# A two-layer graph block: 13 tiles summed by dense blocks and 12 by gathers instead of 12 and 13, the dense tile first, and shorter records in the join

## Chip, cores and metric

The kernel runs on one core of a Trainium2 chip. The metric is the device time of one execution in microseconds (us); lower is better.

## What is computed

There are 3125 nodes with 128 features and 50000 drawn edges plus 3125 self edges, sorted by destination. Two layers follow each other, each with a residual and a layer norm.

```python
deg = segment_sum(ones, dst);  deg_inv = where(deg > 0, 1 / max(deg, 1), 0)
mean = lambda h: segment_sum(h[src], dst) * deg_inv[:, None]
h = relu(x @ W_self1 + mean(x) @ W_neigh1 + b1)
h = h @ W_self2 + mean(h) @ W_neigh2 + b2
x = layernorm(x + h)
for r in range(3):                       # relation type of each edge
    t = x[src] @ W[r].T
    if r == 1: t = t * ((edge_weight + 1) * 0.5)[:, None]
    msgs += t * (edge_type == r)[:, None]
out = segment_sum(msgs, dst) + x
out = relu((out - running_mean) * rsqrt(running_var + 1e-5) * gamma + beta)
x = layernorm(x + out)
```

## The kernel before

The nodes are cut into 25 tiles of 125 (TILES = 25). Each engine has its own program, written out by hand; semaphores order the engines against each other, and within an engine the order of the code is the order of the work. An edge belongs to a destination tile and to a source tile; all edges of one pair of tiles form a bucket, and there are 26 buckets (KEYS = 26: 25 sources and one for the self edges) for a destination tile. The stages, in order of time:

- Reading: the edge list is loaded, checked, and every edge gets its bucket and its rank in the bucket (VectorE, with prefix sums on TensorE).
- Join, lines 967 to 984 (VectorE), 1417 to 1426 (TensorE) and 659 to 663 (ScalarE): for each destination tile VectorE makes a one-hot of the ranks (`rank_hot`, 2304 elements, L971) and a record per edge (`record`, 1872 elements, L977) with four fields: source place, destination place with the type in it, and the weight in two parts (FIELDS = 4). TensorE joins them with 18 products, and ScalarE copies the result into `buckets`. After the last tile SyncE saves `buckets` to DRAM (`slots_dram`), for the last stage; then VectorE takes the type out of the destination place in place (L1009 to L1011), for which it waits until the save is over (L1007).
- Adjacency, lines 1012 to 1018 (VectorE) and 1429 to 1449 (TensorE): each tile has two halves of 14 and 12 buckets (SPLIT). For each half VectorE makes the one-hots of the source places and those of the destination places (`tile_hot`, one instruction each, L1000, 1792 or 1536 elements), TensorE multiplies them, and ScalarE copies counts of edges into `adj`. The half's buffer is single: VectorE waits on `first_used` or `self_ready` before it writes the next tile's half.
- First and second convolution with the adjacency (L1459, L1501), the first layer norm, and the product with the three W (L1512), whose rows go to `y_table` in DRAM.
- Last layer, with two ways to sum a tile's messages. In a *gathered* tile GpSimd issues 18 indirect transfers of rows of `y_table` into one of two buffers (`gather`, L601); VectorE makes 18 weighted destination one-hots (`destinations`, L1151), and TensorE sums with 18 products (`gathered`, L1580). In a *dense* tile VectorE makes five planes of one-hots for each half from the saved records (`one_hots_between`, L1132 to L1144, six instructions of 1792 or 1536 elements a half); TensorE builds from them a small adjacency block for each of the 26 buckets (`build`, L1542 to L1544) in one of three banks, ScalarE copies it (`keep_blocks`), and TensorE uses it (`use`, L1556 to L1558). At the end of a dense tile ScalarE and VectorE take the sums out (`copy_sums`, `join_sums`, L1170), and TensorE multiplies them by W (`dense_out`, L1526).

In the last layer the even tiles (13) are gathered and the odd ones (12) dense. TensorE does dense(0), gathered(0), dense(1), gathered(1), and so on to gathered(12); `dense_out` of a dense tile lies inside the next dense tile. ScalarE copies the indices of a gather (`feed`) when the gathered tile two before it is done. VectorE normalises tiles in pairs of one gathered and the next dense tile (`norm_in`, `norm_out`, lines 1174 to 1219), the last tile alone, and SyncE stores each pair (L512), then the last tile (L514).

## Time and profile before

| | us |
|---|---|
| median of 3 runs | 819.58 |
| lowest and highest of them | 815.75 and 819.79 |
| the profiled execution's own time | 818.74 |
| its span, first to last instruction | 817.0 |
| busy in it: TensorE, VectorE, ScalarE, GpSimd | 619.5, 600.0, 351.4, 284.2 |

The span is what the trace covers; 1.74 us of the profiled execution's time lie outside it. The stages of the span are the join from about 92 to 152 us, the adjacency from 159 to 257, the two convolutions to 465, and the last layer from about 479 to the end. In the rows below TensorE is PE (its weight loads PEld), VectorE DVE, ScalarE ACT, GpSimd POOL and SyncE SP (SPq: its queue). A time is the start from the beginning of the span, then the duration; the brackets at a row's end give how long the engine had been idle before it and what ended that.

### The profile page before, as it was taken

The page shows a single profiled execution, that of the slowest core. Times are in us where ns is not written, and L with a number is a line of the kernel's source. Part 1 is how long each engine was busy: PE and PEld are TensorE (multiplying, and loading weights), DVE is VectorE, ACT ScalarE, POOL GpSimd, SP SyncE. Part 2 cuts the span into 40 slices and gives each one's busy share as a digit, 9 for nine tenths or more (in the row PEclk, how much of TensorE's full clock was granted, in tenths as well). Part 3 has the DMA queues.
Part 4 walks back from the last instruction along what each step waited for, and adds up shares of the span by engine and source line. Part 5 has one row for each costly group of instructions (what it writes and reads, how often), then busy time and mean ns, then how long its engine had stood idle before and what let it go on. Part 6 is the DMA issues. An engine that isn't in the chain of part 4 may idle for free.

```text
span 817.0 us, 18716 instructions
## 1 busy us (share of the span) xinstructions
PE 619.5 (76%) x5603; PEld 566.4 (69%) x5603; DVE 600.0 (73%) x1382; ACT 351.4 (43%) x1189; POOL 284.2 (35%) x295
## 2 busy tenths in 40 slices
PE   0053266566658999999999963999889988989953
PEld 0031255465557999998999753998889988988843
DVE  4899899799995566665666697387976877787641
ACT  4100011288885233233333452566557655657520
POOL 3442000000000000000000048777777777777772
PEclk9996566566776999999999987999999999999985
DMA  4400000000000000000113311112111111211120
GB/s 100 57 6 3 35 0 0 33 0 0 0 0 1 2 1 0 0 2 10 38 54 97 95 54 42 53 53 56 52 56 50 51 54 52 58 53 47 55 64 25
DMA packets 36883, 28.75 MB, mean 35 GB/s; under 512 B 14376, under 2 KB 32603, under 8 KB 36843
## 3 DMA queue, kind: packets, MB, share of 16 engines
q0 software_dynamic: 8512, 15.84, 7.0%
q1 hardware_dynamic: 23579, 12.08, 5.3%
q10 hardware_dynamic: 4752, 0.33, 0.5%
q8 instruction: 20, 0.33, 0.2%
q14 instruction: 20, 0.16, 0.1%
HBM read 20.48 MB, written 7.76 MB: 35 GB/s over the span
## 4 chain that ended last, share of the span: by engine, by line
PE 31%; POOL 30%; DVE 16%; issue 15%; DMA 2%; ACT 2%; SPq 1%; DVEq 1%; ACTq 0%; POOLq 0%; PEldq 0%
POOL big L601 30%; PE ps L1459 9%; PE ps L1501 8%; PE ps L1444 4%; DVE pairs L1000 4%; DVE big L971 2%; DVE big L977 2%; PE ps L1512 2%; PE ps L1482 1%; PE ps L1483 1%; DVE big L914 1%; ACT big L639 1%; ACT big L652 1%; PE ps L1580 1%; DMA y_table<-features 1%
## 5 line engine op out<-in xcount | busy, mean ns | idle before, releaser
L652 ACT ACTIVATE big<-ps 125x125 f32<-125x125 f32 (+4 forms) x811 | 251.8, 374 | 80.2 <-PE ps L1444 22.9
L601 POOL DMA_INDIRECT big<-y_table,big x234 | 252.3, 1078 | 83.4 <-issue 82.8
L548 POOL IOTA big<- 128x256 f16 (+4 forms) x6 | 4.7, 797 | 395.9 <-PE ps L1501 395.5
L1558 PE MATMUL ps<-big,x_sb 125*128 125x125 f32 x600 | 116.3, 276 | 0.0
L652 ACT ACTIVATE slots<-ps 128x104 f32 (+2 forms) x75 | 22.4, 298 | 179.7 <-PE ps L1424 116.6
L1000 DVE TENSOR_TENSOR pairs<-slots 128x1792 bf16<-128x1792 f16 (+1 forms) x100 | 95.0, 1017 | 6.2 <-PE ps L1444 3.8
L1580 PE MATMUL ps<-big 128*125 128x128 f32 x468 | 63.6, 301 | 42.6 <-DMA big<-y_table,big 42.6
L1444 PE MATMUL ps<-pairs 128*128 128x125 bf16 x625 | 64.2, 276 | 39.5 <-DVE pairs L1000 21.3
L1558 PEld LDWEIGHTS ps<-big,x_sb 125*128 125x128 f32 x600 | 90.6, 191 | 3.6
L1580 PEld LDWEIGHTS ps<-big 128*125 128x125 f32 x468 | 61.6, 214 | 44.1 <-issue 36.2
L1542 PE MATMUL ps<-big 128*128 128x250 f16 x312 | 86.8, 282 | 6.7 <-DVE big L1144 6.7
L1556 PE MATMUL ps<-big 125*128 125x250 f16 x312 | 85.1, 273 | 4.2 <-ACT big L652 4.2
L1444 PEld LDWEIGHTS ps<-pairs 128*128 128x128 bf16 x625 | 52.8, 125 | 47.1 <-ACT big L652 28.4
L1557 PE MATMUL ps<-big 125*128 125x250 f16 x312 | 84.1, 270 | 0.0
L1459 PE MATMUL ps<-features,big 125*125 125x257 f16 x625 | 75.4, 277 | 1.1 <-ACT big L652 1.1
L1501 PEld LDWEIGHTS ps<-pairs,big 125*125 (+1 forms) x625 | 69.7, 136 | 9.0 <-issue 3.9
L1459 PEld LDWEIGHTS ps<-features,big 125*125 (+1 forms) x625 | 72.6, 139 | 3.4 <-ACT big L652 1.1
L1501 PE MATMUL ps<-pairs,big 125*125 125x256 f16 x625 | 72.2, 273 | 1.9 <-DVE pairs L1057 1.9
L1151 DVE TENSOR_SCALAR big<-big 128x125 f32<-128x125 f32 x234 | 71.8, 365 | 0.0
L1544 PE MATMUL ps<-big 128*128 128x125 f16 x312 | 69.4, 222 | 0.0
L1543 PE MATMUL ps<-big 128*128 128x125 f16 x312 | 69.0, 221 | 0.0
L1424 PE MATMUL ps<-big 128*128 128x104 f16 x450 | 39.8, 271 | 31.4 <-DVE big L977 31.4
(222 smaller groups left out, 1040.4 us busy)
## 6 DMA issues: line engine op xcount, KB each, us to landing
y_table<-features SPq DMA_DIRECT2D x25, 187.5 KB
big<-y_table,big POOLq DMA_INDIRECT x234
x_sb<-in_x SPq DMA_DIRECT2D x1, 1562.5 KB
out<-big SPq DMA_DIRECT2D x12, 125.0 KB
slots_dram<-slots SPq DMA_DIRECT2D x1, 650.0 KB, 3.0
big<-slots_dram SPq DMA_DIRECT2D x1, 650.0 KB, 7.4
scales_dram<-big SPq DMA_DIRECT2D x2, 225.0 KB, 2.8
big<-scales_dram SPq DMA_DIRECT2D x1, 450.0 KB, 4.9
```

The source lines that it names most:

```text
L601: pool.indirect_dma_start(out=feat_t[:, u, j * F:(j + 1) * F], out_offset=None, in_=y_table, in_offset=bass.IndirectOffsetOnAxis(ap=idx_t[ ...
L652: copy = lambda o, a: nc.scalar.activation(o, a, ACT.Copy)
L1000: return V.tensor_tensor(both_hot[h][:, f, :].rearrange("p (g n c) -> p g n c", n=PLACES, c=2), every_place(place_iota, w // 2), by_place( ...
L1151: made = V.tensor_scalar(dst_t[:, u, j * P:(j + 1) * P], place_f, scales_in[:, one(c)], scales_in[:, one(c + COLS)], ALU.is_equal, ALU.mult)
L1444: last = mm(ps[:, g * BANK + n * P:g * BANK + (n + 1) * P], s_hot[:, b // 2, :, b % 2], d_hot[:, b // 2, 0:P, b % 2], start=True, stop=True)
L1459: last = mm(conv_bank(k, 0, 2 * F + 1)[0:P, :], adj[:, one(t), b * P:(b + 1) * P].rearrange("p a n -> p (a n)"), xhl[:, b, 0:2 * F + 1], s ...
L1501: last = mm(conv_bank(k, 0, 2 * F)[0:P, :], adj[:, one(t), b * P:(b + 1) * P].rearrange("p a n -> p (a n)"), ghl[:, b, :], start=(b == 0), ...
L1542: mm(ps[:, o:o + 2 * P], hot(0), pair, start=True, stop=True)
L1556: mm(ps[:, HIGH:HIGH + 2 * P], high, a02[:, at, :], start=first, stop=last)
L1557: mm(ps[:, LOWER:LOWER + 2 * P], lower_part, a02[:, at, :], start=first, stop=last)
L1558: mm(ps[:, FULL:FULL + P], x1_self[:, u, :] if last else x_sb[:, b, :], a1[:, at, :], start=first, stop=last).then_inc(block_used, 1)
L1580: last = mm(ps[0:P, GATHERED:GATHERED + F], dst_t[:, u, j * P:(j + 1) * P], feat_t[:, u, j * F:(j + 1) * F], start=(j == 0), stop=(j == J ...
```

## The change

*Last layer.* The even tiles (13) are now dense and the odd ones (12) gathered. TensorE does dense(0), dense(1), gathered(0), dense(2), gathered(1), and so on to dense(12), `dense_out(12)` and gathered(11). GpSimd's last gather is gone. VectorE normalises dense tile 0 alone and then pairs of a gathered tile and the next dense one; SyncE stores in the same grouping.

*Join.* Of the four fields only the dense tiles need the weights, since only they read the saved records. For the odd tiles the record has two fields (936 elements), for the even ones two halves of two fields (two instructions). The loop runs in trips of four tiles with four buffers (SORTED), 6 trips and the last tile by itself. GpSimd clears `buckets` first, and ScalarE copies three pieces for a tile instead of one: the record, and the source places of each half into a new buffer `hot_places`, side by side with room for the destination places.

*Adjacency.* VectorE takes the type out into new buffers (`places_less_type`), first for 24 tiles and, after the one-hots of tile 0, for the last tile, so it no longer waits for the save to DRAM; that wait moves ahead of the first convolution. The one-hots of a half, source and destination places together, are one instruction (3584 or 3072 elements).

The diff, cut to what matters (renamed indices in ScalarE's `copy_sums` and `roots` and in VectorE's `norm_in` and `norm_out` are left out; there, m stands for the pair, and m = 0 is dense tile 0 alone):

```diff
+        def fields_of(k):
+
+            return 2 if k % 2 else FIELDS
...
+                sp.wait_ge(out_ready, 1)
+                sp.dma_start(nodes[:, 0, :], result[:, 0, :]).then_inc(out_stored[0], 16)
                 with sp.Fori(0, PAIRS) as q:
-                    sp.wait_ge(out_ready, q * 2 + 2)
-                    sp.dma_start(nodes[:, bass.ds(q * 2, 2), :], result[:, bass.ds(q * 2, 2), :]).then_inc(out_stored[0], 16)
-                sp.wait_ge(out_ready, TILES)
-                sp.dma_start(nodes[:, TILES - 1, :], result[:, TILES - 1, :]).then_inc(out_stored[0], 16)
+                    sp.wait_ge(out_ready, q * 2 + 3)
+                    sp.dma_start(nodes[:, bass.ds(q * 2 + 1, 2), :], result[:, bass.ds(q * 2 + 1, 2), :]).then_inc(out_stored[0], 16)
...
             iota(rank_iota, [[1, RANKS], [0, 2]]).then_inc(ident_made, 1)
+            nc.gpsimd.memset(buckets, 0.0).then_inc(buckets_cleared, 1)
             iota(place_iota, [[1, PLACES], [0, 2]], base=1).then_inc(ident_made, 1)
...
-                gather(PAIRS, 0, False)
...
+                def keep_sorted(t, k):
+                    width = fields_of(k) * KEYS
+                    act.wait_ge(sorted_out, t + (SLOTS + 1))
+                    copy(buckets[:, one(t), 0:width],
+                         ps[:, k * BANK:k * BANK + width].rearrange("p (a f) -> p a f", a=1))
+                    for h, w in enumerate(SPLIT):
+                        kept = copy(hot_places[:, one(t), h * 2 * SPLIT[0]:h * 2 * SPLIT[0] + w],
+                                    ps[:, k * BANK + h * SPLIT[0]:k * BANK + h * SPLIT[0] + w].rearrange(
+                                        "p (a f) -> p a f", a=1))
+                    kept.then_inc(sorted_kept, 1)
...
+                    copy(idx_t[:, u, :], rows_in[:, bass.ds(q * (2 * J) + J, J)]).then_inc(idx_ready, 1)
...
+                def make_record(t, k):
+                    dve.wait_ge(sorted_out, t + (SLOTS + 1 - SORTED))
...
+                    for half, values in enumerate((places_of, weights_of)[0:fields_of(k) // 2]):
+                        made = V.tensor_tensor(
+                            record[:, k, half * HALF_RECORD:(half + 1) * HALF_RECORD].rearrange(
+                                "p (a f g) -> p a f g", a=JP, f=2).rearrange("p a f (b c) -> p (a f) b c", c=2),
...
+                                [ROWS, JP, 2, KEYS, 2]),
+                            ALU.mult)
+                    made.then_inc(rank_hot_ready, 1)
+
+                with dve.Fori(0, SORT_TRIPS) as i:
+                    for k in range(SORTED):
+                        make_record(i * SORTED + k, k)
+                make_record(TILES - 1, 0)
...
-                dve.wait_ge(sorted_kept, nth(DTRIPS + 1, SLOTS - 1))
...
+                def tile_hot(t, h):
+
+                    w, at = SPLIT[h], 2 * h * SPLIT[0]
                     return V.tensor_tensor(
-                        both_hot[h][:, f, :].rearrange("p (g n c) -> p g n c", n=PLACES, c=2), every_place(place_iota, w // 2),
-                        by_place(buckets[:, one(t), at:at + w], w // 2), ALU.is_equal)
-
+                        both_hot[h].rearrange("p f (g n c) -> p (f g) n c", n=PLACES, c=2), every_place(place_iota, w),
+                        by_place(hot_places[:, one(t), at:at + 2 * w], w), ALU.is_equal).then_inc(hots_ready[h], 1)
+
+                def places_less_type(a, b):
+
+                    dve.wait_ge(sorted_kept, SLOTS + b)
+                    source = buckets[:, a:b, KEYS:2 * KEYS]
+                    step(V.tensor_scalar(type_part[:, a:b, :], source, TYPE_STEP + 0.5, -float(TYPE_STEP), ALU.is_gt, ALU.mult))
+                    step(V.tensor_tensor(less_type[:, a:b, :], source, type_part[:, a:b, :], ALU.add))
+                    step(V.tensor_scalar(type_part[:, a:b, :], less_type[:, a:b, :], TYPE_STEP + 0.5, -float(TYPE_STEP),
+                                         ALU.is_gt, ALU.mult))
+                    for h, w in enumerate(SPLIT):
+                        keys = slice(h * SPLIT[0], h * SPLIT[0] + w)
+                        made = V.tensor_tensor(hot_places[:, a:b, 2 * h * SPLIT[0] + w:2 * h * SPLIT[0] + 2 * w],
+                                               less_type[:, a:b, keys], type_part[:, a:b, keys], ALU.add)
+                    step(made)
+
+                places_less_type(0, TILES - 1)
                 for h in range(2):
-                    tile_hot(0, h, 0)
-
-                dve.wait_ge(slots_saved, 16)
-                dst_place = buckets[:, :, KEYS:2 * KEYS]
-                for r in range(2):
-                    step(V.tensor_scalar(type_part, dst_place, TYPE_STEP + 0.5, -float(TYPE_STEP), ALU.is_gt, ALU.mult))
-                    step(V.tensor_tensor(dst_place, dst_place, type_part, ALU.add))
-                for h in range(2):
-                    tile_hot(0, h, 1).then_inc(hots_ready[h], 1)
+                    tile_hot(0, h)
+                places_less_type(TILES - 1, TILES)
                 with dve.Fori(1, TILES) as t:
                     for h in range(2):
                         dve.wait_ge((first_used, self_ready)[h], t + 1)
-                        tile_hot(t, h, 0)
-                        tile_hot(t, h, 1).then_inc(hots_ready[h], 1)
+                        tile_hot(t, h)
...
+                dve.wait_ge(slots_saved, 16)
...
+                def dense_step(d, u):
+
+                    join_sums(d - 1)
+                    if not (isinstance(d, int) and d < 3):
+                        dve.wait_ge(tile_done, d - 2)
+                    one_hots_between(d, 1, False, lambda part: destinations(d - 1, u, part))
+                    norm_in(d - 1, 0)
+                    if isinstance(d, int) and d == PAIRS:
+                        for part in range(5):
+                            norm_in(d - 1, part + 1)
+                    else:
+                        one_hots_between(d + 1, 0, False, lambda part: norm_in(d - 1, part + 1))
+                    norm_out(d - 1)
...
+                dense_step(1, 0)
+                dense_step(2, 1)
...
+                        dense_step(i * 2 + (u + 1), u)
+                dense_step(PAIRS - 1, 0)
+                dense_step(PAIRS, 1)
+                join_sums(PAIRS)
+                dve.wait_ge(out_ready, 2 * PAIRS - 1)
                 for part in range(6):
-                    destinations(PAIRS, 0, part)
...
+                norm_out(PAIRS)
...
                 dense(0, 0, True)
+                dense(1, 1)
                 gathered(0, 0, 0, True)
-                dense(1, 1)
-                gathered(1, 1, 0)
                 with pe.Fori(1, PAIRS // 2) as i:
-                    for u in range(2):
-                        dense(i * 2 + u, u)
-                        gathered(i * 2 + u, u, i)
-                dense_out(PAIRS - 1)
-                gathered(PAIRS, 0, PAIRS // 2)
+                    dense(i * 2, 0)
+                    gathered(i * 2 - 1, 1, i - 1)
+                    dense(i * 2 + 1, 1)
+                    gathered(i * 2, 0, i)
+                dense(PAIRS, 0)
+                dense_out(PAIRS)
+                gathered(PAIRS - 1, 1, PAIRS // 2 - 1)
```

On TensorE, where the first gathered tile of the last layer stands before (`L1580` is a gathered tile, `L1542` to `L1544` are a dense tile's builds, `L1556` to `L1558` its uses):

```order
L1556 MATMUL ps<-big 128x250
L1557 MATMUL ps<-big 128x250
L1558 MATMUL ps<-big 128x125
L1580 MATMUL ps<-big 125x128 x18
L1542 MATMUL ps<-big 128x250
L1543 MATMUL ps<-big 128x125
L1544 MATMUL ps<-big 128x125
```

The same place of the change, at the end of dense(0); its lines 1579 to 1581 are the builds and 1593 to 1595 the uses:

```order
L1593 MATMUL ps<-big 128x250
L1594 MATMUL ps<-big 128x250
L1595 MATMUL ps<-big 128x125
L1579 MATMUL ps<-big 128x250
L1580 MATMUL ps<-big 128x125
L1581 MATMUL ps<-big 128x125
```

The 18 products of gathered(0) no longer stand between dense(0) and dense(1); they come behind dense(1).

On TensorE at the end of the program, before (`L1526` is `dense_out`):

```order
L1557 MATMUL ps<-big 128x250
L1558 MATMUL ps<-big 128x125
L1580 MATMUL ps<-big 125x128 x18
L1589 REGISTER_ALU
L1589 COMPARE_AND_BRANCH
L1526 MATMUL ps<-features,big 125x128 x3
L1580 MATMUL ps<-big 125x128 x18
```

and of the change (`L1563` is `dense_out`, `L1617` a gathered tile):

```order
L1593 MATMUL ps<-big 128x250
L1594 MATMUL ps<-big 128x250
L1595 MATMUL ps<-big 128x125
L1563 MATMUL ps<-features,big 125x128 x3
L1617 MATMUL ps<-big 125x128 x18
```

Before, two gathered tiles follow the last dense one; now one does, and the last `dense_out` stands ahead of it.

On VectorE at the end of the join and the start of the adjacency, before (`L1000` is a one-hot, `L1010` and `L1011` take the type out):

```order
L977 TENSOR_TENSOR big<-big 128x1872
L967 REGISTER_ALU
L967 COMPARE_AND_BRANCH
L1000 TENSOR_TENSOR pairs<-slots 128x1792
L1000 TENSOR_TENSOR pairs<-slots 128x1536
L1010 TENSOR_SCALAR pairs<-slots 128x650
L1011 TENSOR_TENSOR slots<-slots,pairs 128x25x26
L1010 TENSOR_SCALAR pairs<-slots 128x650
L1011 TENSOR_TENSOR slots<-slots,pairs 128x25x26
L1000 TENSOR_TENSOR pairs<-slots 128x1792
L1000 TENSOR_TENSOR pairs<-slots 128x1536
```

and of the change (`L991` is the rank one-hot, `L998` a half of a record, `L1026` a one-hot, `L1034` to `L1040` take the type out):

```order
L991 TENSOR_TENSOR big<-big 128x2304
L998 TENSOR_TENSOR big<-big 128x936 x2
L1034 TENSOR_SCALAR slots<-slots 128x624
L1035 TENSOR_TENSOR slots<-slots 128x624
L1036 TENSOR_SCALAR slots<-slots 128x624
L1040 TENSOR_TENSOR slots<-slots 128x24x14
L1040 TENSOR_TENSOR slots<-slots 128x24x12
L1026 TENSOR_TENSOR pairs<-slots 128x3584
L1026 TENSOR_TENSOR pairs<-slots 128x3072
L1034 TENSOR_SCALAR slots<-slots 128x26
...
```

Five instructions for 24 tiles now stand ahead of the first one-hots, and five small ones for the last tile behind them; the one-hots are two instead of four.

## Rows read from the trace of the kernel before

**Rows 1.** Busy time of each engine (and its instructions) in a stretch of the last layer

```profile
core 0: us, PE busy (x) PEld busy (x) DVE busy (x) ACT busy (x) POOL busy (x), PEclk, DMA share, GB/s
...
557.80:657.60 99.80, 91.82 (x897) 86.27 (x897) 77.65 (x176) 60.06 (x228) 77.85 (x73) 0.98 0.19 54
```

**Rows 2.** Costliest groups: line, engine, operation, shapes, count; busy us, mean ns; idle before

```profile
L601 POOL DMA_INDIRECT big<-y_table,big x234 | 252.3, 1078 | 83.4 <-issue 82.8 <-ACT big L652 0.6
...
L915 DVE TENSOR_TENSOR big<-big 128x11700 f16<-128x11700 f16 x1 | 6.3, 6252 | 0.0
```

**Rows 3.** Timeline of the join: start, duration, engine, line, operation

```profile
97.04 1.35 DVE L971 TENSOR_TENSOR big<-big 128x2304 f16<-128x2304 f16 x1
...
97.18 1.74 PE L1424 MATMUL ps<-big 128*128 128x104 f16 x18 [0.57 <-DVE big L977]
98.31 1.12 DVE L977 TENSOR_TENSOR big<-big 128x1872 f16 x1
99.07 0.26 ACT L652 ACTIVATE slots<-ps 128x104 f32 x1 [2.05 <-PE ps L1424]
99.36 1.35 DVE L971 TENSOR_TENSOR big<-big 128x2304 f16<-128x2304 f16 x1
```

**Rows 4.** Timeline from the last record to the second tile's one-hots

```profile
149.19 1.12 DVE L977 TENSOR_TENSOR big<-big 128x1872 f16 x1
...
155.54 0.49 DVE L1010 TENSOR_SCALAR pairs<-slots 128x650 f16<-128x650 f16 x1 [0.94 <-DMA slots_dram<-slots]
...
158.89 2.80 PE L1444 MATMUL ps<-pairs 128*128 128x125 bf16 x25 [6.78 <-DVE pairs L1000]
...
160.69 3.83 DVE L1000 TENSOR_TENSOR pairs<-slots 128x1792 bf16<-128x1792 f16 x4 [1.07 <-PE ps L1444]
```

**Rows 5.** Timeline of the adjacency, VectorE and TensorE

```profile
176.80 15.05 DVE L1000 TENSOR_TENSOR pairs<-slots 128x1792 bf16<-128x1792 f16 x16 [0.20 <-PE ps L1444]
...
200.10 3.83 DVE L1000 TENSOR_TENSOR pairs<-slots 128x1792 bf16<-128x1792 f16 x4 [0.20 <-PE ps L1444]
...
202.33 2.99 PE L1444 MATMUL ps<-pairs 128*128 128x125 bf16 x25 [1.02 <-ACT big L652]
...
204.13 6.70 DVE L1000 TENSOR_TENSOR pairs<-slots 128x1792 bf16<-128x1792 f16 x7 [0.20 <-PE ps L1444]
```

**Rows 6.** TensorE's busy time and granted clock (1.00 is 2.4 GHz), same stage

```profile
178.90:182.90 4.00, 1.91 (x29) 1.00 0.00 0
...
198.90:202.90 4.00, 2.97 (x29) 0.50 0.00 0
```

**Rows 7.** Timeline of GpSimd's indirect transfers in the last layer

```profile
492.29 1.70 POOL L601 DMA_INDIRECT big<-y_table,big  x1 [0.30 <-issue]
...
508.51 0.94 POOL L601 DMA_INDIRECT big<-y_table,big  x1 [0.30 <-issue]
...
801.76 0.94 POOL L601 DMA_INDIRECT big<-y_table,big  x1 [0.30 <-issue]
```

**Rows 8.** Timeline of the last layer: a sum's join, gathered tiles, a dense_out

```profile
497.95 0.42 DVE L1170 SCALAR_TENSOR_TENSOR big<-ps,big 128x250 f32<-128x250 f32 x1 [2.78 <-ACT big L743]
...
509.89 5.67 PE L1580 MATMUL ps<-big 128*125 128x128 f32 x36 [12.56 <-DMA big<-y_table,big]
...
557.82 4.23 PE L1580 MATMUL ps<-big 128*125 128x128 f32 x36 [0.89 <-DMA big<-y_table,big]
...
582.99 4.20 PE L1580 MATMUL ps<-big 128*125 128x128 f32 x36 [2.18 <-DMA big<-y_table,big]
...
787.11 0.92 PE L1526 MATMUL ps<-features,big 128*125 128x128 f32 x6 [1.19 <-DVE big L1170]
```

**Rows 9.** Timeline of the end: the last pair's norm, then the last tile's

```profile
788.07 0.29 DVE L1187 TENSOR_TENSOR big<-ps,x_sb 125x128 f32<-125x128 f32 x1 [0.81 <-PE ps L1526]
...
791.28 0.60 DVE L1217 TENSOR_SCALAR big<-big,mv,rstd 125x128 f32<-125x128 f32 x2
...
804.35 6.88 PE L1580 MATMUL ps<-big 128*125 128x128 f32 x36 [16.32 <-DMA big<-y_table,big]
...
814.21 0.31 SPq L514 DMA_DIRECT2D out<-big  x1
```

213 lines of the change are left out of this document (94 added, 119 removed).

## The prediction

> **What bounds the kernel now.** I read the busy time by stretches first, then the costliest groups, then the timeline of each stage that the change touches. In the last layer two engines are nearly full: over 99.8 us TensorE is busy for 91.8 us and GpSimd for 77.9 us, in 73 transfers [rows 1]. GpSimd's gaps are all "issue": 82.8 of its 83.4 idle us are the 0.30 us behind each transfer and one wait at the start [rows 2, 7]. So it never waits for a buffer or an index; it is the engine that sets the pace. TensorE does wait, and for the transfers: 0.89 and 2.18 us in front of two gathered tiles, 12.56 us in front of the first, 16.32 us in front of the last [rows 8, 9]. The reader is to see that the last layer is GpSimd's 234 transfers end to end, with the last tile's products and norm behind them, and that TensorE stands idle at both ends of it.
>
> In the join and the adjacency VectorE sets the pace. In the join its instructions follow each other without idle time, while TensorE waits 0.57 us in each tile [rows 3]. In the adjacency there are two regimes. At a granted clock of 0.50 (1.2 GHz) VectorE waits 0.20 us for TensorE once a tile, and a tile takes 204.13 - 200.10 = 4.03 us; at 1.00 (2.4 GHz) VectorE runs 16 one-hots in 15.05 us without a pause, 3.74 us for a tile's four [rows 5, 6].
>
> **Last layer: what GpSimd saves.** A transfer alone takes 0.94 us plus 0.30 us; beside back-to-back one-hots on VectorE it took 1.70 us [rows 7]. Taking 0.945 us as the time alone, 234 of them make 221.1 us of the 252.3 us measured [rows 2], so VectorE's work lengthened them by 31.2 us in all, 2.6 us for each of 12 dense tiles. The change takes 18 transfers away (18 x 1.248 = 22.5 us) and adds a dense tile (2.6 us). GpSimd ended at 802.70 us [rows 7]; it should end at 782.8 us on the old time axis.
>
> On this lengthening the Trainium skill, "SBUF — State Buffer", section "Who interferes with whom", says that a VectorE instruction with two SBUF inputs and a GpSimd instruction that reads SBUF exclude each other for the whole instruction. By that rule the extra dense tile could hold transfers up for as long as its 12 one-hots last; the rows give about a quarter of that, and a rival below takes the full price.
>
> **Last layer: does TensorE keep up?** Dense(0) ended at 509.89 - 12.56 = 497.33 us. From one gathered tile's end (557.82 + 4.23) to the next one's start less its wait (582.99 - 2.18) a dense tile takes 18.76 us [rows 8]. Now dense(1) follows at once. Its first use needs the sums of dense(0) taken out, and that ended at 497.95 + 0.42 = 498.37 us [rows 8], 1.04 us after dense(0); three builds cover 0.7 us of it, estimated as three of 27 parts of a dense tile. So TensorE is ready for gathered(0) at 516.5 us, later than its data (509.89). From there a pair takes 18.76 + 4.2 = 22.96 us on TensorE against 18 x 1.248 + 2.6 = 25.1 us on GpSimd (from 557.82 to 582.99, two tiles that waited for data, it is 25.17). The delay of 6.6 us is made good after three or four tiles, and from there the data set the pace again. GpSimd doesn't stall either: gathered(0) frees its buffer at about 521 us, some 9 us before the second gather ends. VectorE's 77.65 us in four pairs [rows 1] are 19.4 us each, under both.
>
> **Last layer: the end.** The last gather holds the one-hots of only half a dense tile, so it takes 22.5 + 1.3 = 23.8 us. Data of gathered(10) are there at 782.8 + 1.65 - 23.8 = 760.7 us, where 1.65 us is the step from GpSimd's end (802.70) to the products (804.35) [rows 9]. Then: gathered(10) 4.2, dense(12) 18.76, taking out its sums 1.04, `dense_out` 0.92 [rows 8], gathered(11) 4.2; that is 789.8 us. Gathered(11)'s own data came at 784.4 us, so TensorE, not GpSimd, makes the last 5 us. The tail now norms two tiles. Before, one tile needed 814.21 - 811.23 = 2.98 us from the products' end (804.35 + 6.88) to the store; two need one more addition (0.33) and, by the pair before, 791.88 - 788.07 = 3.81 us [rows 9], with 0.14 us of hand-over 4.28 us. The store's 817.0 - 814.21 = 2.79 us I leave as it is, though it carries two tiles; 0.3 us more would not matter. The last layer ends at 796.9 us instead of 817.0: **-20.1 us**. Of this, 2.7 us come from the last products running behind busy work (4.2 us) and not after 16 us of idleness (6.88 us). Bounds: no lengthening by the new dense tile gives 2.6 us more; if gathered(10) and gathered(11) both cost 6.88 us, 5.4 us less.
>
> **Join.** VectorE's step is 98.31 - 97.04 = 1.27 us for the rank one-hot and 1.05 us for the record, 58.0 us for 25 tiles [rows 3]. The largest instruction of this kind ran 11700 elements in 6.25 us [rows 2], 0.534 ns each; with 1872 elements in 1.05 us that leaves 0.05 us fixed. A half record of 936 elements is then 0.55 us: 13 even tiles of 2.37 us and 12 odd ones of 1.82 us are 52.7 us, **-5.3 us**. Bounds: half of 1.05 us, or 0.60 us (a little above the 0.49 us of 650 elements [rows 4]), give -6.3 and -3.5. TensorE's 1.74 us fits even into 1.82, with four buffers; ScalarE's three copies, at 0.26 us each at most, are hidden too [rows 3]. GpSimd's clearing lies far ahead of the join, where GpSimd has nothing else to do.
>
> **From join to adjacency.** Let T be 149.19 + 1.05 = 150.24 us, the last record's step. TensorE's first product came at 158.89 and VectorE went on to the second tile at 160.69 [rows 4], T + 10.45, since the save held up the type instructions until 155.54. Now the type of 24 tiles needs their copies: tile 23's record was ready 2.37 us before T, less 1.74 and 0.78 leaves a wait of about 0.2. Three instructions of 624 elements at 0.51 us and two of 336 and 288 at about 0.3 us make 2.15; the merged one-hots (3584 x 0.534 ns + 0.05 = 1.96, and 1.69) end at T + 6.0; five tiny ones, 0.17 us each, at T + 6.85. So the second tile starts 3.6 us earlier: **-3.6 us**. Bounds: nothing lost in steps, -4.5; tiny ones at 0.49 us, -2.0.
>
> **Adjacency.** Two one-hots in one save the fixed 0.05 us: in the slow regime one such saving lies on the loop of VectorE and TensorE, in the fast one two. With 24 tiles, three quarters of them slow, that is 18 x 0.05 + 6 x 0.10 = **-1.5 us**. Bounds: none and -2.4; should the clock stay at 0.50 throughout, +1.7 (6 x 0.29).
>
> Sum: 817.0 - 20.1 - 5.3 - 3.6 - 1.5 = 786.5 us of span; with the 1.74 us outside 788.2 us. The profiled execution took 818.74 us, 0.84 us under the median of three; I put the time at **788.5 us**.
>
> **Rivals.**
> 1. *The join gains are lost* (chance 0.10). If the halves or the strided reads of `hot_places` run slower, the 10.4 us of the three early terms vanish: 799 us. For it: no row shows these shapes. Against it: VectorE's cost per element is the same from 1872 to 11700 elements [rows 2, 3].
> 2. *Exclusive one-hots* (0.06). If each of the 12 added one-hots holds a transfer for its whole length, the new dense tile costs 3 x 3.74 = 11.2 us and not 2.6 us: 797 us. For it: 1.70 against 0.94 us. Against it: the mean over the layer. This is the rule named above, at its full price.
> 3. *The fast clock holds in the adjacency* (0.10). The granted clock stays at 1.00, and 18 slow tiles fall from 3.98 to 3.64 us: 6.1 us less, 782 us. For it: it was at 1.00 for stretches. Against it: it fell back to 0.50 each time, and the merged one-hots change little in what TensorE does [rows 5, 6].
> 4. *Slower than before* (0.04). TensorE now does two dense tiles on end at the start of the last layer; if the granted clock fell to 0.50 there, as it does in the adjacency [rows 6], pairs would pass from 22.96 towards 46 us. The point is where 516.5 + 11 x pair + 2 + 11.3 reaches 827.4 (817.0 plus the 10.4 saved earlier): a pair of 27.1 us, about 18% of the time at the lower clock. Beyond it the kernel is slower, at a third of the time by over 20 us. Against it: over four pairs before it was 0.98 [rows 1].
> 5. *In between* (0.07): pairs of 25 to 27 us, or both shortfalls, end between 800 and 815 us; three parts in seven of that at no more than 0.5% gained.
>
> The forecast itself has 0.63, with its own range from 783 to 794 us by the bounds above. The range that leaves out two in ten takes in rivals 1 to 3: 778 to 802 us. A measurement of this kernel tells about 0.5%, 4.1 us, from no change. Faster: 0.63 + 0.10 + 0.06 + 0.10 + 0.04 = 0.93; same 0.03; slower 0.04.
>
> **What would show it.** Right: 216 transfers whose idle time is all "issue", ending 30 us earlier; TensorE without the 12.56 us hole after dense(0), waiting for data from about the fourth gathered tile; one `dense_out` straight ahead of the last gathered tile; odd join tiles with a step near 1.82 us; VectorE in the adjacency within 7 us of the last record. Wrong: GpSimd waiting on an index or a buffer; dense tiles well above 18.8 us; one-hots of 3584 elements above 2.1 us; an adjacency clock of 0.50 throughout.

## The result, and the profile after

| | before | changed |
|---|---|---|
| median, us | 818.68 (815.75 to 819.79, 4 runs) | 792.58 (791.53 to 794.14, 4 runs) |
| profiled execution: its time, its span | 818.74, 817.0 | 793.02, 791.3 |

The ratio is 0.9689, with a 95% interval from 0.9666 to 0.9711. The kernel is 26 us faster; the forecast was 30 us, 788.5 us. The span is 4.8 us longer than forecast, and the rows below show where. Lines are those of the changed kernel: the transfers of a gather L612, the one-hots of the last layer L1166 to L1178, the destinations L1185, the norm L1220 to L1257, `dense_out` L1563, the gathered products L1617.

**Join and adjacency**, VectorE's timeline of the changed kernel (answers to [rows 3 to 5]):

```profile
92.61 1.36 DVE L991 TENSOR_TENSOR big<-big 128x2304 f16<-128x2304 f16 x1 [0.37 <-DVE big L987]
...
95.00 1.35 DVE L991 TENSOR_TENSOR big<-big 128x2304 f16<-128x2304 f16 x1
96.27 0.64 DVE L998 TENSOR_TENSOR big<-big 128x936 f16 x1
96.82 1.35 DVE L991 TENSOR_TENSOR big<-big 128x2304 f16<-128x2304 f16 x1
...
144.92 0.63 DVE L998 TENSOR_TENSOR big<-big 128x936 f16<-128x936 f16 x1
145.47 0.31 DVE L1034 TENSOR_SCALAR slots<-slots 128x624 f16<-128x624 f16 x1
...
152.11 3.69 DVE L1026 TENSOR_TENSOR pairs<-slots 128x3584 bf16<-128x3584 f16 x2 [0.34 <-DVE slots L1040]
156.09 10.90 DVE L1026 TENSOR_TENSOR pairs<-slots 128x3584 bf16<-128x3584 f16 x6 [0.29 <-PE ps L1481]
...
171.24 3.69 DVE L1026 TENSOR_TENSOR pairs<-slots 128x3584 bf16<-128x3584 f16 x2 [0.28 <-PE ps L1481]
175.21 2.02 DVE L1026 TENSOR_TENSOR pairs<-slots 128x3584 bf16<-128x3584 f16 x1 [0.28 <-PE ps L1481]
```

An even tile steps in 95.00 - 92.61 = 2.39 us, an odd one in 96.82 - 95.00 = 1.82. The last record's step ends at T = 145.47 instead of 150.24, and the second tile's one-hots come at T + 6.64. A slow tile of the adjacency takes 175.21 - 171.24 = 3.97 us (4.03 before), a fast one 10.90 / 3 = 3.63 (3.74). The stage ends with the first product of the first convolution, at 246.35 (257.01 before).

**Last layer, TensorE** (timeline; answers to [rows 8, 9]; of the first three gathered tiles the rows hold only the first products; the last row is SyncE's store of the last two tiles):

```profile
505.50 0.60 PE L1617 MATMUL ps<-big 128*125 128x128 f32 x4
...
529.07 0.70 PE L1617 MATMUL ps<-big 128*125 128x128 f32 x4 [0.72 <-DMA big<-y_table,big]
...
554.29 0.48 PE L1617 MATMUL ps<-big 128*125 128x128 f32 x2 [2.25 <-DMA big<-y_table,big]
...
753.36 5.88 PE L1617 MATMUL ps<-big 128*125 128x128 f32 x36 [1.96 <-DMA big<-y_table,big]
...
778.88 0.92 PE L1563 MATMUL ps<-features,big 128*125 128x128 f32 x6 [1.09 <-DVE big L1204]
779.63 4.13 PE L1617 MATMUL ps<-big 128*125 128x128 f32 x36
...
788.16 0.27 SPq L524 DMA_DIRECT2D out<-big  x1
```

TensorE's first product of the layer is at 466.60 (477.54 before). Its hole of 12.56 us behind dense(0) is gone, and gathered(0) starts without a wait; from gathered(1) on most gathered tiles wait for their rows again.

**Last layer, GpSimd.** The group of its transfers (idle time: in front of them), then the windows row of the same stretch as [rows 1], and single transfers of the timeline with VectorE's instructions beside them:

```profile
L612 POOL DMA_INDIRECT big<-y_table,big x216 | 242.9, 1124 | 77.1 <-issue 76.8 <-ACT big L662 0.3
```

```profile
557.80:657.60 99.80, 92.01 (x901) 86.48 (x900) 76.42 (x173) 60.01 (x228) 77.86 (x73) 0.98 0.18 52
```

```profile
467.67 4.90 POOL L612 DMA_INDIRECT big<-y_table,big  x1 [11.62 <-issue]
...
479.32 1.69 POOL L612 DMA_INDIRECT big<-y_table,big  x1 [0.30 <-issue]
480.12 1.09 DVE L1173 TENSOR_TENSOR big<-big 128x1792 f16<-128x1792 f16 x1
481.12 1.09 DVE L1175 TENSOR_TENSOR big<-big 128x1792 f16<-128x1792 f16 x1
481.32 1.70 POOL L612 DMA_INDIRECT big<-y_table,big  x1 [0.30 <-issue]
...
497.36 1.08 DVE L1166 TENSOR_TENSOR big<-big 128x1792 f16<-128x1792 f16 x1
498.36 0.28 DVE L1230 TENSOR_TENSOR big<-big 125x128 f32<-125x128 f32 x1
498.57 1.09 DVE L1168 TENSOR_TENSOR big<-big 128x1792 f16<-128x1792 f16 x1
...
497.61 5.27 POOL L612 DMA_INDIRECT big<-y_table,big  x1 [0.30 <-issue]
```

GpSimd still waits for little but the issue (76.8 of its 77.1 idle us), and its pace between the waiting gathered tiles is the old one: 77.86 us in 73 transfers against [rows 1]. But two transfers took 4.90 and 5.27 us, where the longest of a dense tile before took 1.82. Beside the first, VectorE ran dense(0)'s second half from 466.37 to 471.66: six one-hots of 1536 elements, a new one every 0.87 us, with no destinations between them any more, since no gathered tile lies ahead. Beside the second it ran the first half of dense tile 2, where the norm operations between the one-hots are those of tile 0 alone: 128 elements and 0.20 us, not two tiles' 256 and 0.33.

What one-hots cost a gather is the sum of its 18 transfers less 18 x 0.945 us. By tile that was 6.60, 0.29, 2.71, 2.61, ... before, and is 7.43, **7.69**, 2.59, 2.68, 1.84, 2.61, ... now: 15.1 us in the first two tiles instead of 6.9. The total is 242.9 - 216 x 0.945 = 38.8 us; the prediction had 31.2 + 2.6 = 33.8.

### The profile page after: what moved, and what is told of

Read it like the earlier page. It is cut to its first block, busy times and chain, and to the rows that moved or that the text cites. A ratio compares the mean times of both kernels' runs of the same rounds, so it can differ in the third digit from the quotient of the medians.

```text
span 791.3 us, 19125 instructions
## 1 busy us (share of the span) xinstructions
PE 623.3 (79%) x5755; PEld 570.1 (72%) x5755; DVE 598.5 (76%) x1346; ACT 368.7 (47%) x1293; POOL 276.6 (35%) x278
## 4 chain that ended last, share of the span: by engine, by line
PE 36%; POOL 27%; DVE 15%; issue 13%; ACT 4%; ACTq 2%; DMA 2%; DVEq 1%; PEldq 0%; POOLq 0%
POOL big L612 27%; PE ps L1496 9%; PE ps L1538 9%; DVE pairs L1026 4%; PE ps L1456 3%; ACT big L662 3%; PE ps L1481 3%; PE ps L1549 2%; DVE big L998 2%; PE ps L1519 1%; PE ps L1520 1%; PE ps L1617 1%; DVE big L936 1%; ACT big L649 1%; DVE big L937 1%
## 5 line engine op out<-in xcount | busy, mean ns | idle before, releaser
L662 ACT ACTIVATE big<-ps 125x125 f32<-125x125 f32 (+3 forms) x864 | 265.4, 374 | 86.7 <-PE ps L1581 25.1
L612 POOL DMA_INDIRECT big<-y_table,big x216 | 242.9, 1124 | 77.1 <-issue 76.8
L1595 PE MATMUL ps<-big,x_sb 125*128 125x125 f32 x650 | 125.9, 275 | 0.0
L662 ACT ACTIVATE slots<-ps 128x125 f32<-128x125 f32 (+6 forms) x125 | 26.1, 247 | 170.3 <-PE ps L1456 107.5
L1593 PE MATMUL ps<-big 125*128 125x250 f16 x338 | 92.1, 272 | 4.7 <-ACT big L662 4.7
L1026 DVE TENSOR_TENSOR pairs<-slots 128x3584 bf16<-128x3584 f16 (+1 forms) x50 | 91.5, 1886 | 4.3 <-PE ps L1481 3.9
L1594 PE MATMUL ps<-big 125*128 125x250 f16 x338 | 91.1, 269 | 0.0
L1581 PE MATMUL ps<-big 128*128 128x125 f16 x338 | 75.2, 222 | 0.0
L1580 PE MATMUL ps<-big 128*128 128x125 f16 x338 | 74.7, 221 | 0.0
L1617 PE MATMUL ps<-big 128*125 128x128 f32 x432 | 55.3, 290 | 15.5 <-DMA big<-y_table,big 15.5
L1185 DVE TENSOR_SCALAR big<-big 128x125 f32<-128x125 f32 x216 | 67.0, 364 | 0.0
L1617 PEld LDWEIGHTS ps<-big 128*125 128x125 f32 x432 | 53.4, 203 | 17.0 <-DMA big<-y_table,big 17.0
L1456 PE MATMUL ps<-big 128*128 128x104 f16 (+1 forms) x450 | 34.1, 256 | 32.0 <-DVE big L998 31.0
```

The lines of the kernel that those rows point to most:

```text
L612: pool.indirect_dma_start(out=feat_t[:, u, j * F:(j + 1) * F], out_offset=None, in_=y_table, in_offset=bass.IndirectOffsetOnAxis(ap=idx_t[ ...
L662: copy = lambda o, a: nc.scalar.activation(o, a, ACT.Copy)
L1026: return V.tensor_tensor(both_hot[h].rearrange("p f (g n c) -> p (f g) n c", n=PLACES, c=2), every_place(place_iota, w), by_place(hot_plac ...
L1581: mm(ps[:, o + 2 * P:o + 3 * P], hot(0), hot(4)[:, 0:P], start=False, stop=True).then_inc(block_built, 1)
L1593: mm(ps[:, HIGH:HIGH + 2 * P], high, a02[:, at, :], start=first, stop=last)
L1594: mm(ps[:, LOWER:LOWER + 2 * P], lower_part, a02[:, at, :], start=first, stop=last)
```

## Experiments

Beside `join_only`, `layer_only`, `gap_wide` and `gap_none` the kernel before took 818.40 us (median), beside `no_hots`, `gap_both`, `gap_swap` and `unmerged` 817.59, beside `pause_one`, `tiny_one` and `two_drain` 817.45, and beside `drained` 818.57. From the first convolution's first product to the last layer's first, a stretch that none of them but `drained` changes, the other profiled executions took from 218.8 to 223.0 us. So a time from one execution can be off by some us, and where it matters the last layer alone is compared, from TensorE's first product to the end of the span (324.7 us in the changed kernel).

**The two parts alone.** `join_only` takes the hunks of the join and the adjacency only; before's dense tiles are the odd ones, so the fields go to those. `layer_only` takes the last layer's hunks and leaves join and adjacency as they were.

```diff
# join_only, against the change's own line
-                return 2 if k % 2 else FIELDS
+                return FIELDS if k % 2 else 2
# layer_only, TensorE's loop
-                        dense(i * 2 + u, u)
-                        gathered(i * 2 + u, u, i)
+                    dense(i * 2, 0)
+                    gathered(i * 2 - 1, 1, i - 1)
+                    dense(i * 2 + 1, 1)
+                    gathered(i * 2, 0, i)
```

> The join and adjacency part of the change alone, with the last layer of before (the odd tiles carry four fields, since there the odd tiles are dense). If the traces are read rightly, the last layer starts 10.9 us earlier and is as long as before (339 us): about 808 us against 818.7, 10.5 to 11.3 us less. If the earlier stages only look faster because the last layer hid something of them, it is less than 9 us.

Measured: 807.11 us, ratio 0.9867 [0.9836, 0.9898], 11.3 us saved, where the three early terms of the prediction make 10.4. Its 234 transfers took 252.6 us, as before, with none over 1.83.

> The last layer of the change alone, with the join and adjacency of before. If the two parts add up, it gains 14.8 us: about 804 us, and the transfers are lengthened by 38 to 39 us in all, with two of them near 5 us long, as in the changed kernel. If the long transfers come from where the earlier stages leave the engines in time, they are absent here and the gain is near the 20 us that were forecast: about 799 us.

Measured: 804.83 us, ratio 0.9823 [0.9799, 0.9847], 13.6 us saved where the prediction's term is 20.1; 216 transfers in 244.8 us, and both long ones are there (4.98 and 5.27). So the two parts add up (11.3 + 13.6 = 24.9 us, against 26.1 for both together), and the shortfall lies in the last layer by itself.

**Longer breaks, and none, in the second place.** `gap_wide` makes tile 0's norm operations twice as wide, with tile 1's input as ballast; `gap_none` moves them behind the six one-hots.

```diff
# gap_wide, norm_in
-                    n = 1 if alone else 2
+                    n = 2
+                        if alone:
+                            V.tensor_copy(z_t[:, 1, :], x_sb[:, one(1), :].rearrange("p a f -> p (a f)"))
...
# gap_none, dense_step
-                    if isinstance(d, int) and d == PAIRS:
+                    if isinstance(d, int) and d in (1, PAIRS):
+                        if d == 1:
+                            one_hots_between(2, 0, False, nothing)
```

> The changed kernel, but the five norm instructions of dense tile 0 work on 256 elements instead of 128 (the second half is a copy that nothing uses), so that they part the one-hots of dense tile 2 by about 0.34 us instead of 0.20. If the 5.27 us transfer is GpSimd shut out by one-hots that follow too closely, it falls to about 1.7 us, tile 1 of the gathers is lengthened by 2.6 us instead of 7.7, GpSimd ends 4 to 5 us earlier and the kernel takes 787.5 to 789.5 us. If the shortfall lies with TensorE (pairs, clock, the end), nothing moves: 792 to 794 us.

> The changed kernel, but the one-hots of dense tile 2's first half follow each other with nothing between them, and dense tile 0's norm comes behind them. In the traces six one-hots of 1792 elements back to back lengthened transfers to 1.7 us each (2.3 us in all), while five of 1536 back to back made one of 4.90 us. If any break under 0.3 us shuts GpSimd out, one transfer stays near 5 us and the time is as in the changed kernel, 792 to 794 us; if only certain spacings do, the transfers there take 1.7 us each and the kernel takes 788 to 790 us.

Measured: 790.30 us for `gap_wide` (ratio 0.9652 [0.9631, 0.9672]), 796.02 for the one execution of `gap_none`. The transfer at the second place, in `gap_wide`'s timeline with VectorE's operations beside it, and then in `gap_none`'s:

```profile
498.14 1.08 DVE L1166 TENSOR_TENSOR big<-big 128x1792 f16<-128x1792 f16 x1
499.14 0.41 DVE L1232 TENSOR_TENSOR big<-big 125x256 f32<-125x256 f32 x1
499.47 1.08 DVE L1168 TENSOR_TENSOR big<-big 128x1792 f16<-128x1792 f16 x1
...
498.21 1.82 POOL L612 DMA_INDIRECT big<-y_table,big  x1 [0.30 <-issue]
```

```profile
499.57 6.88 POOL L612 DMA_INDIRECT big<-y_table,big  x1 [0.30 <-issue]
```

More work on VectorE made the transfer 3.45 us shorter and the kernel 2.3 us faster (789.89 to 790.78 us against 791.53 to 794.14; the last layer took 321.3 us instead of 324.7); with nothing between the one-hots the transfer was longer still (6.88 us; last layer 325.5). So what stands between the one-hots is a cause of the long transfer. The gain is smaller than expected: the lengthening of the first two gathered tiles fell from 7.43 + 7.69 = 15.1 us to 9.28 + 2.94 = 12.2, by 2.9 us. The first place, with 4.94 us, was left as it was.

**No one-hots at all.** `no_hots` leaves out the one-hots of dense tiles 2 to 12, so that these tiles multiply what stood in the buffers before and the result is not the layer's.

```diff
# one_hots_between
+                    if not (isinstance(d, int) and d < 2):
+                        for part in range(6):
+                            fill(part)
+                            if part == 4:
+                                dve.sem_inc(hots_made[h], 1)
+                        return
# dense_step
+                    if not (isinstance(d, int) and d < 2):
+                        dve.wait_ge(out_ready, d * 2 - 3)
```

> Leaves out the one-hots of dense tiles 2 to 12 in the last layer, so those tiles multiply stale one-hots. Theory (GpSimd's transfers are lengthened by VectorE's one-hots and by nothing else): from the third tile on each transfer takes 0.94 to 1.05 us, GpSimd's last one ends near 745 instead of 776, TensorE no longer waits for rows and its own pair of 22.96 us sets the pace: gathered(11) ends at 505.5 + 11 x 22.96 + 4.1 = 762 us, and the time is about 771 us. Rival (the lengthening comes from TensorE's or the other DMA traffic): transfers stay at 1.12 us on the mean and the time at 790 us.

Measured: 770.69 us, ratio 0.9423 [0.9399, 0.9446]. Its group of transfers and the same stretch of the layer:

```profile
L612 POOL DMA_INDIRECT big<-y_table,big x216 | 214.2, 992 | 77.1 <-issue 76.1 <-ACT big L662 0.9
```

```profile
557.80:657.60 99.80, 98.30 (x992) 92.83 (x990) 35.67 (x132) 66.87 (x254) 75.72 (x80) 1.00 0.20 57
```

From the second gathered tile on the lengthening is at most 0.4 us a tile, though the destinations still run; the first long transfer, where the one-hots were kept, is there with 5.00 us. So VectorE's one-hots make nearly the whole of the lengthening. TensorE is now full (98.30 of 99.80 us), from gathered(2) at 550.78 to gathered(10) at 732.41 in pairs of 22.70 us (the last pair, to 756.93, has two `dense_out` in it). With this order of TensorE's work that is the floor under any better spacing of the one-hots: some 22 us below the changed kernel.

**What holds the first long transfer?** Six kernels put something, an operation or a wait, between the one-hots of dense(0)'s second half (`gap_both`, `gap_swap`, `pause_one`, `two_drain`, all on top of `gap_wide`; `tiny_one` on the changed kernel, in both places) or behind every one-hot of the layer (`drained`, on the changed kernel). `gap_swap` is `gap_both` with `gathered(11)` ahead of `dense_out(12)`. The pauses have 256 elements (`tiny_one`: 64); the 512 of the first expectation below is a slip.

```diff
-                one_hots_between(0, 1, True, nothing)
+                one_hots_between(0, 1, True, pause)
# pause(part), part < 5, with xt = x_sb[:, 0:2, :] and out = result[:, 2 * part + 2:2 * part + 4, :]
+ gap_both   V.tensor_tensor(out, xt, xt, ALU.add)
+ pause_one  V.tensor_scalar(out, xt, 2.0, None, ALU.mult)
+ two_drain  step(V.tensor_tensor(out, xt, xt, ALU.add))      # waits until it is done
+ tiny_one   V.tensor_scalar(result[:, 2 * part + 2, 0:64], x_sb[:, 0, 0:64], 2.0, None, ALU.mult)
# gap_swap
-                dense_out(PAIRS)
                 gathered(PAIRS - 1, 1, PAIRS // 2 - 1)
+                dense_out(PAIRS)
```

> The widened norm of gap_wide, and five operations of 512 f32 elements (into result tiles that are written again later) between the one-hots of dense(0)'s second half, where five operations of 1536 elements ran back to back. Theory (an indirect transfer that starts beside one-hots which follow each other without a break of about 0.3 us is shut out until the row of them ends): the transfer of 4.94 us falls to 1.4 to 1.9 us, the first gathered tile's lengthening from 9.28 to some 6, and with GpSimd's end the run ends about 3 us earlier than gap_wide: 787 us. Rival (the long transfer is one of the layer's start, code or index loading): it stays at 4.9 us and the time at 790.

> gap_both with the last gathered tile ahead of dense_out on TensorE. In the changed kernel dense_out (0.92 us, behind a wait of 1.09 us for VectorE) stands between the end of dense(12) and gathered(11). Theory (gathered(11)'s rows are there by then): the products end 0.9 to 2 us earlier and the run with them, 0.9 us under gap_both. Rival (dense_out's result comes later by as much, and the last norm waits for it just the same): the same time within 0.3 us.

Measured: 790.39 us (ratio 0.9651 [0.9628, 0.9674]) and 790.05 us (0.9671 [0.9641, 0.9701]): no gain over `gap_wide`, and none by the swap that stands clear of its executions (787.75 to 795.65 us). `gap_both`'s timeline:

```profile
468.17 0.95 DVE L1168 TENSOR_TENSOR big<-big 128x1536 f16<-128x1536 f16 x1
469.03 0.42 DVE L1196 TENSOR_TENSOR big<-x_sb 125x256 f32<-125x256 f32 x1
469.37 0.95 DVE L1171 TENSOR_TENSOR big<-big 128x1536 f16<-128x1536 f16 x1
...
468.27 6.56 POOL L612 DMA_INDIRECT big<-y_table,big  x1 [11.63 <-issue]
```

The transfer did not get shorter but longer, though the break was 0.34 us, as in `gap_wide`. The theory of "a break of about 0.3 us" fell here.

As to the swap, the trace bears its theory out and the times do not. In `gap_swap` gathered(11) began at 774.01, right behind dense(12) and without a wait, and from dense(12)'s end to the end of the span it took 786.1 - 774.15 = 12.0 us, against 788.8 - 775.30 = 13.5 in `gap_both`. But in that execution gathered(10), ahead of dense(12), took 5.88 us at a mean granted clock of 0.71, and in `gap_both`'s 4.23 us at 1.00, which took about as much back. Whether the swap gains on the mean stays open.

> gap_both with another kind of pause in dense(0)'s second half: a scalar multiplication of 256 f32 elements, which reads one array, as the destinations do, where gap_both added two arrays of 256 f32 elements (and so read two). In gap_both the transfer took 6.56 us and in the changed kernel 4.90; both ended 0.94 us, the time of a transfer alone, behind the start of the first instruction after the one-hots, a reciprocal, which reads one array. Theory (operations that read two arrays, one behind the other, hand over to none, and one that reads a single array lets the transfer in): the transfer falls from 4.9 to at most 1.8 us, the time to 787 us against 790 of gap_wide. Rival (the first transfer of the layer is long for a reason of its own): 5 to 6.6 us again and 790 us.

> The changed kernel with very short operations that read one array (scalar multiplication of 64 f32 elements, some 0.1 us) between dense(0)'s second-half one-hots, and behind the first three norm operations of 128 elements between dense(2)'s first-half one-hots. It parts what kind of operation from how long a break. If the kind decides: both long transfers (4.90 and 5.27 us) fall to 1.9 us or less. If the break has to last about 0.3 us: both stay above 3 us in the first place, and the second falls perhaps, since its breaks grow from 0.20 to 0.3 us.

> gap_both with the two-array pauses each waited for before the next one-hot is issued, so that VectorE stands empty for some 0.06 us between them, as it does between the norm operations that depend on each other. If an empty engine lets the transfer in, whatever the operation: the transfer of 6.56 us falls to 2 us or less. If only the kind of the operation does: it stays at 5 to 7 us.

Measured: `pause_one` 790.89 us (0.9661 [0.9632, 0.9691]), and in one execution each `tiny_one` 788.62 and `two_drain` 784.89. The transfer in the first place took 5.88 us in `pause_one` (it ended, like those of 4.90 and 6.56 us, 0.99 us behind the start of the reciprocal, and not the 0.94 of the expectation); `tiny_one`'s timeline has it and the one behind it, then that of the second place; last come `two_drain`'s first transfers:

```profile
466.60 2.55 POOL L612 DMA_INDIRECT big<-y_table,big  x1 [11.61 <-issue]
469.46 1.60 POOL L612 DMA_INDIRECT big<-y_table,big  x1 [0.30 <-issue]
...
496.69 5.58 POOL L612 DMA_INDIRECT big<-y_table,big  x1 [0.30 <-issue]
```

```profile
465.56 1.04 POOL L612 DMA_INDIRECT big<-y_table,big  x1 [11.55 <-issue]
466.91 0.98 POOL L612 DMA_INDIRECT big<-y_table,big  x1 [0.31 <-issue]
468.19 0.95 POOL L612 DMA_INDIRECT big<-y_table,big  x1 [0.30 <-issue]
```

"The kind of operation decides" fell too: an operation that reads one array let nothing in for 5.88 us. `tiny_one` met neither of its theories: 2.55 us in the first place is over the 1.9 of the one and under the 3 of the other, and the second place kept its long transfer. With a wait for each pause, the five transfers beside these one-hots took 0.95 to 1.04 us, as the theory of the empty engine had it. `two_drain` is the fastest version that computes everything, 7.7 us under the changed kernel by one execution. Part of that is earlier stages (its first transfer began 2.1 us earlier than in the changed kernel); 791.3 - 467.67 = 323.6 against 783.3 - 465.56 = 317.7, 5.9 us, are the last layer's. Against `gap_wide` the waited pauses alone are worth 321.3 - 318.7 = 2.6 us of it, by one trace each.

> The changed kernel, where in the last layer VectorE waits for the completion of each one-hot but the last of a half before it goes on, so that the engine runs empty five times in each half. In two_drain, waits of this kind between the one-hots of one half brought the transfers beside them to 0.95 to 1.04 us (4.90 before), at a price of 0.13 us of VectorE each. Theory (the transfer gets in whenever VectorE runs empty): transfers of about 1.0 us throughout, 216 of them some 215 us instead of 242.9; VectorE rises from 19.1 to 20.4 us a pair and stays under TensorE's 22.96, which then sets the pace as it did without one-hots: 771 to 775 us. Rival (a break in which the transfer gets in must be there at the right moment, and the norm's and destinations' operations that follow without one close it again): transfers of 1.1 us on the mean as before, and 788 to 793 us; or VectorE's longer halves hold TensorE up.

```diff
# one_hots_between: each one-hot but the last of a half
+                    def drained(k, made):
+                        made.then_inc(hot_done, 1)
+                        dve.wait_ge(hot_done, d * 10 + (5 * h + k + 1))
+                        fill(k)
+                    drained(0, V.tensor_tensor(hot(4), places, typ(1), ALU.is_equal))
```

Measured: 811.37 us, ratio 0.9918 [0.9890, 0.9947]: 19 us slower than the changed kernel. Its group, then VectorE and GpSimd side by side in dense(0)'s second half and in a half with destinations:

```profile
L612 POOL DMA_INDIRECT big<-y_table,big x216 | 260.5, 1206 | 77.1 <-issue 77.1
```

```profile
470.11 0.96 DVE L1172 TENSOR_TENSOR big<-big 128x1536 f16<-128x1536 f16 x1
471.10 0.96 DVE L1173 TENSOR_TENSOR big<-big 128x1536 f16<-128x1536 f16 x1
...
469.79 1.19 POOL L612 DMA_INDIRECT big<-y_table,big  x1 [11.62 <-issue]
471.28 1.62 POOL L612 DMA_INDIRECT big<-y_table,big  x1 [0.30 <-issue]
```

```profile
580.15 0.95 DVE L1172 TENSOR_TENSOR big<-big 128x1536 f16<-128x1536 f16 x1
581.29 0.85 DVE L1183 TENSOR_SCALAR big<-big 128x125 f32<-128x125 f32 x3 [0.18 <-DVE big L1172]
582.06 0.95 DVE L1173 TENSOR_TENSOR big<-big 128x1536 f16<-128x1536 f16 x1
...
582.23 1.60 POOL L612 DMA_INDIRECT big<-y_table,big  x1 [0.30 <-issue]
584.13 1.61 POOL L612 DMA_INDIRECT big<-y_table,big  x1 [0.30 <-issue]
```

In the first place the theory held: the waits part the one-hots by 0.99 us instead of 0.87, with no operation between them, and the transfers there took 1.19, 1.62 and 1.66 us where one of 4.90 us had been. Its "1.0 us throughout" fell, and the rows of the half with destinations say why. One-hots there follow each other every 1.91 us, and so do the transfers: 1.60 + 0.30. A transfer begins 0.17 us after a one-hot's start (582.23 behind 582.06) and ends at 583.83, which is 0.94 us, the time of one alone, behind 582.89, when that one-hot is about over. The next transfer begins 0.16 us into the next one-hot. The two engines are locked in step. The same sum fits every steady stretch: steps of 1.34 us (one-hot and 256-element norm) with transfers of 1.03, of 1.63 (destinations between, changed kernel) with 1.33, two one-hots of 1.00 with 1.70; in `drained` itself also 1.47 with 1.16 and 1.76 with 1.45. So a wait added to VectorE's step is added to GpSimd's transfer, and only a step near 0.94 + 0.30 = 1.24 us would cost nothing (an estimate). `two_drain`'s was 1.33. This reading was made after the last run and has no run of its own. The one-hots are not held up in turn: in dense(1)'s first half of the changed kernel they follow each other every 1.00 us (480.12, 481.12), each with 0.8 or 0.9 us of a transfer beside it, and those of dense(0)'s first half, ahead of the first transfer, do so too.

With steps up to 1.30 us the transfer may also be shut out for several one-hots, and what decides it stays open. It is no chance: the kernels that leave a place as it was repeat its transfer, 4.90 to 5.00 us in the first (six traces) and 5.27 in the second (three). The places by the step from one-hot to one-hot:

| place, kernel | step, us | between the one-hots | transfer, us |
|---|---|---|---|
| first, changed | 0.87 | nothing | 4.90 |
| first, `tiny_one` | 0.97 | 64 elements, one array | 2.55 |
| first, `pause_one` | 1.07 | 256, one array | 5.88 |
| first, `gap_both` | 1.20 | 256, two arrays | 6.56 |
| first, `two_drain` | 1.33 | the same, waited for | 1.04 |
| first, `drained` | 0.99 | a wait | 1.19, 1.62, 1.66 |
| second, `gap_none` | 1.00 | nothing | 6.88 |
| second, changed | 1.20 | 128, two arrays | 5.27 |
| second, `tiny_one` | 1.30 | 128 and 64 | 5.58 |
| second, `gap_wide` | 1.33 | 256, two arrays | 1.82 |
| dense(1), first half, changed | 1.00 | nothing | 1.69, 1.70 |
| dense(1), first half, `drained` | 1.13 | a wait | 0.94 to 1.83 |

At 1.33 us and above no transfer was held back by more than one one-hot. From 0.87 to 1.30 us and without a wait, seven of eight places held a transfer back over two to six, and dense(1)'s first half, with nothing between, over one. Where VectorE waited, at 0.99, 1.13 and 1.33 us, none was held back by more than one: it is the wait, more than the length of the step, that let the transfers of the first place in. On this the Trainium skill, "SBUF — State Buffer", section "Who interferes with whom", says that a VectorE instruction with two SBUF inputs and a GpSimd instruction that reads SBUF exclude each other for one whole instruction, and that the order of issue decides who waits. The lock-step agrees (a transfer stands until the one-hot ends); waits over five and six instructions do not follow from it, and no one-hot is seen to wait for a transfer. Here the measurements decide.

**The merged one-hot of the adjacency.** `unmerged` makes two one-hots for each half again.

```diff
-                    return V.tensor_tensor(
-                        both_hot[h].rearrange("p f (g n c) -> p (f g) n c", n=PLACES, c=2), every_place(place_iota, w),
-                        by_place(hot_places[:, one(t), at:at + 2 * w], w), ALU.is_equal).then_inc(hots_ready[h], 1)
+                    for f in range(2):
+                        made = V.tensor_tensor(
+                            both_hot[h][:, f, :].rearrange("p (g n c) -> p g n c", n=PLACES, c=2), every_place(place_iota, w // 2),
+                            by_place(hot_places[:, one(t), at + f * w:at + f * w + w], w // 2), ALU.is_equal)
+                    return made.then_inc(hots_ready[h], 1)
```

> The changed kernel with two one-hots for each half of the adjacency again instead of one of both fields. Theory (each instruction costs 0.05 us and more beside its elements, two per tile saved over 25 tiles): 1.5 to 2.1 us slower than the changed kernel, about 794.4 us, all in the adjacency stage. Rival (a merged one-hot only holds the first half's matmuls back for longer, or nothing hangs on it): 792.6 us within 0.5.

Measured: 798.25 us (792.54 to 801.32, 6 runs), ratio 0.9757 [0.9722, 0.9793]. That is more than either theory gives, and the profile can explain only a part of it, since its execution was among the shorter ones (span 792.4, 1.1 us over the changed kernel). There a tile steps in 4.04 us at the low clock and 15.05 / 4 = 3.76 at the high one (3.97 and 3.63 merged):

```profile
156.03 3.83 DVE L1027 TENSOR_TENSOR pairs<-slots 128x1792 bf16<-128x1792 f16 x4 [0.22 <-PE ps L1483]
160.07 15.05 DVE L1027 TENSOR_TENSOR pairs<-slots 128x1792 bf16<-128x1792 f16 x16 [0.21 <-PE ps L1483]
...
248.48 5.77 PE L1498 MATMUL ps<-features,big 125*125 125x257 f16 x50 [1.49 <-ACT self_count L662]
```

The same row of the changed kernel:

```profile
246.35 7.24 PE L1496 MATMUL ps<-features,big 125*125 125x257 f16 x50 [1.11 <-ACT big L662]
```

From the second tile's one-hots to that product the adjacency lasted 248.48 - 151.97 = 96.5 us against 246.35 - 152.11 = 94.2: 2.3 us longer, though the mean granted clock in the stretch was 0.68 and not 0.66. The convolutions, which are the same, took 218.8 us instead of 220.3 in that execution, so 1.1 us of it is left in the span. So merging saves 0.07 us in a slow and 0.13 in a fast tile, near the 0.05 and 0.10 of the prediction's term and about as much as the theory gives; what the executions near 800 us did differently stays open.

## Why the prediction was right, and where it was off

The mechanism was right: the last layer is GpSimd's transfers end to end, and 18 of them fewer, a busy TensorE at the start and an earlier join make the kernel faster. Of 30.5 us of span, 25.7 came.

- **Join**, -5.3 predicted: T moved by 4.77 us, of which the join's 25 steps gave 4.97 and its start 0.20 less. Steps of 2.39 and 1.82 us, where 2.37 and 1.82 were forecast.
- **Join to adjacency**, -3.6: T + 6.64 instead of T + 10.45, -3.8.
- **Adjacency**, -1.5: 94.24 us from 152.11 instead of 96.32 from 160.69, -2.1. The clock alternated as before, so rival 3 did not come.
- **Convolutions**: a further -0.28. The last layer starts 10.94 us earlier.
- **Last layer**, -20.1: 324.70 us instead of 339.46, **-14.76**. The whole shortfall, 5.3 us, is here.

In the last layer, "TensorE is ready for gathered(0) at 516.5" was met: less the 10.94 us it is 505.56, and gathered(0) ran at 505.50. The pair of 22.96 us on TensorE was met in `no_hots`, with 22.70. "18 transfers away" was met too. The step that was mis-sized is the term **"and adds a dense tile (2.6 us)"**. It took the mean lengthening for the new tile, though by gathered tile the old ones ran from 0.3 to 6.6 us. The new tile's one-hots, and those that now lie beside the first gathers, stand closer together than their like before: without destinations in dense(0)'s second half, with a norm of one tile in dense tile 2's first. Two transfers of 4.90 and 5.27 us are the price, 8.3 us more than two alone, and 5.0 us more in all than the 33.8 us of the sum (a common tile costs a little less than 2.6: 2.4 us on the mean of nine). GpSimd's last transfer ended at 776.06 instead of 782.8 - 10.94 = 771.9: 4.2 us late. [Rows 7] show 1.70 us beside back-to-back one-hots as the worst, and the sum allowed for nothing longer; it was only one case of the table above.

The other 1.1 us are at the end. From GpSimd's last transfer to the last product it took 783.76 - 776.06 = 7.7 us instead of 7.0, since gathered(10) needed 5.88 us and not 4.2: the granted clock was 0.80, 0.50 and 0.84 in the three stretches of 2 us after it began, behind a wait of 1.96 us (it began 0.6 us sooner against GpSimd's end than forecast, which made good a part). The norm to the store took 4.40 us (4.28 forecast), the store 3.14 (2.79).

"The delay is made good after three or four tiles" was wrong in time, since GpSimd was late: gathered(1) waited already.

Rival 2, exclusive one-hots at full price for the new tile, would have cost 8.6 us more than forecast. It named the right resource, and 5.0 us of its price were paid, but by two long transfers and not by one for each of the 12 one-hots. Rival 1 failed with `join_only`. Rival 4 failed: the granted clock was 0.83 on the mean in the first 13.4 us of the paired dense tiles (466.60 to 480.00), and 0.98 from 505.5 to the last product. Rival 5's shortfalls of both parts did not come.

That the time still lies within the forecast's own 783 to 794 us is in part luck: none of the bounds behind that range covers the long transfers, and the early stages gave 0.5 us more than forecast.
